# FFN of a decoder block by tiles of 128 tokens held stationary, rows turned by transposing DMAs

## The edit

The FFN is rewritten. It goes by 16 tiles of 128 tokens. After normalising, ScalarE rounds the rows to float16 (high) and GpSimd takes the rest (low); two DMAs on SP's queue turn each tile, one for each part. SP also issues the tile's load and the store, in this order:

```diff
+            def load(n):
+                if n >= NY:
+                    sp.wait_ge(stored[n % NY], 16 * (n // NY))
+                sp.dma_start(Y[:, n % NY, :], x2_d[n]).then_inc(y_loaded[n % NY], 16)
+
+            def turn(n):
+                sp.wait_ge(hi_ready, n + 1)
+                if n >= 3:
+                    sp.wait_ge(u_ready, n - 2)
+                sp.dma_start_transpose(hT[:, n % 3, 0], hp[:, n % 2, 0, :]).then_inc(ht_landed[n % 3], 16)
+                sp.wait_ge(lo_ready, n + 1)
+                sp.dma_start_transpose(hT[:, n % 3, 1], hp[:, n % 2, 1, :]).then_inc(ht_landed[n % 3], 16)
+
+            def store(n):
+                sp.wait_ge(fin_used, 4 * n + 4)
+                sp.dma_start(out_r[n], Y[:, n % NY, :]).then_inc(stored[n % NY], 16)
+
...
+            for n in range(4):
+                load(n)
+            turn(0)
+            turn(1)
+            for n in range(NTT + 2):
+                if n + 2 < NTT:
+                    turn(n + 2)
+                if n >= 2:
+                    store(n - 2)
+                if 1 <= n and n + 3 < NTT:
```

TensorE now holds a 128 x 128 piece of the turned tokens stationary and moves 512 columns of `Wu1` past it, and 128 or 64 of `Wq`; a matmul over 3 rows adds the bias `bu1`. The query comes out with tokens on the partitions and is turned back by one float32 transpose. The order of the work on TensorE:

```diff
+            def project(n, a, z):
+                if a == 0:
+                    pe.wait_ge(ht_landed[n % 3], 32 * (n // 3 + 1))
+                    if n >= 2:
+                        pe.wait_ge(gelu_ready, n - 1)
+                        pe.wait_ge(qT_ready, n - 1)
+                    if n >= 3:
+                        pe.wait_ge(low_ready, n - 2)
+                    nc.tensor.matmul(banks[n % 2], ones3[0:3, :], brow[0:3, :], start=True, stop=False)
+                q = banks[2 + n % 2]
+                for k in range(a, z):
+                    hi, lo = hT[:, n % 3, 0, k, :], hT[:, n % 3, 1, k, :]
+                    nc.tensor.matmul(banks[n % 2], hi, WT[:, 0, k, :], start=False, stop=False)
+                    nc.tensor.matmul(q[:, 0:2 * BOT], hi, WQT[:, k, :], start=k == 0, stop=False, skip_group_check=True)
+                    nc.tensor.matmul(banks[n % 2], hi, WT[:, 1, k, :], start=False, stop=False)
+                    nc.tensor.matmul(q[:, 0:BOT], lo, WQT[:, k, 0:BOT], start=False, stop=k == KC - 1,
+                                     skip_group_check=True)
+                    last = nc.tensor.matmul(banks[n % 2], lo, WT[:, 0, k, :], start=False, stop=k == KC - 1)
+                if z == KC:
+                    last.then_inc(u_ready, 1)
...
+            for n in range(NTT + 2):
+                if n < NTT:
+                    project(n, 0, 4)
+                if 1 <= n <= NTT:
+                    turn_query(n - 1)
+                if n < NTT:
+                    project(n, 4, 8)
+                if n >= 2:
+                    low_values(n - 2)
+                if 1 <= n <= NTT:
+                    slot_scores(n - 1)
+                if n < NTT:
+                    project(n, 8, 12)
+                if n >= 2:
+                    finish(n - 2, 0, 2)
+                if n < NTT:
+                    project(n, 12, KC)
+                if 1 <= n <= NTT:
+                    turn_weights(n - 1)
+                if n >= 2:
+                    finish(n - 2, 2, 4)
```

VectorE takes over the dot product with `Wu2` (before, on TensorE), and divides by the softmax's sum in the gate. Its order, and the normalising (`hs` is the normalised rows, `yh_ready` GpSimd's sum with the residual):

```diff
+            def normal_h(n):
+                dve.wait_ge(y_loaded[n % NY], 16 * (n // NY + 1))
+                if n >= 2:
+                    dve.wait_ge(yh_ready, n - 1)
+                ts(hs[:, n % 2, :], Y[:, n % NY, :], tab[:, 0, n:n + 1], tab[:, 1, n:n + 1], ALU.subtract, ALU.mult)\
+                    .then_inc(h_ready, 1)
...
+            for n in range(NTT + 2):
+                if 1 <= n <= NTT:
+                    add_query(n - 1)
+                    learned(n - 1)
+                if n >= 2:
+                    gate_middle(n - 2)
+                if n + 2 < NTT:
+                    normal_h(n + 2)
+                if n >= 2:
+                    low_low(n - 2)
+                if 1 <= n <= NTT:
+                    choose(n - 1)
+                if n >= 2:
+                    gate_out(n - 2)
+                    finish(n - 2)
```

ScalarE and GpSimd:

```diff
+            def high(n):
+                act.wait_ge(h_ready, n + 1)
+                if n >= 2:
+                    act.wait_ge(ht_landed[(n - 2) % 3], 32 * ((n - 2) // 3 + 1))
+                nc.scalar.activation(hp[:, n % 2, 0, :], hs[:, n % 2, :], ACT.Copy).then_inc(hi_ready, 1)
...
+            for n in range(NTT):
+                pool.wait_ge(hi_ready, n + 1)
+                if n >= 2:
+                    pool.wait_ge(ht_landed[(n - 2) % 3], 32 * ((n - 2) // 3 + 1))
+                pool.tensor_tensor(hp[:, n % 2, 1, :], hs[:, n % 2, :], hp[:, n % 2, 0, :], ALU.subtract)\
+                    .then_inc(lo_ready, 1)
+                pool.tensor_tensor(Y[:, n % NY, :], Y[:, n % NY, :], hs[:, n % 2, :], ALU.add).then_inc(yh_ready, 1)
```

The weights are laid out by depth on the host, so that the first stage no longer transposes them on TensorE; it splits each with one wide ScalarE and one wide VectorE instruction:

```diff
+    by_depth = lambda w, blocks: w.reshape(blocks, -1, KC, P).transpose(3, 0, 2, 1).reshape(P, -1)
+    laid["L0_ffn_Wu1"] = by_depth(laid["L0_ffn_Wu1"], 1)
+    laid["L0_ffn_Wq"] = by_depth(laid["L0_ffn_Wq"], 1)
+    laid["L0_ffn_Wvd"] = by_depth(laid["L0_ffn_Wvd"], 1)
+    laid["L0_ffn_aux_values"] = by_depth(laid["L0_ffn_aux_values"], SC)
+    laid["L0_ffn_Wvu"] = laid["L0_ffn_Wvu"].T
+    laid["L0_ffn_aux_keys"] = laid["L0_ffn_aux_keys"].T
+    laid["wr_turned"] = laid["L0_ffn_Wr"].T
```

More of the change, by code:

```diff
@@ L28 @@
 RSQRT_MAGIC = float(0x5F3759DF)
[L29 to L32, removed]
+FAR = -1.0e38
+NTT = B * NT
+NY = 6
+VALUE_LIFT = 512.0
+PICKED = 3.0e38
 PIECES = []
@@ L51 @@
 CTX_AFTER = {1: (0, 0), 2: (0, 1), 3: (0, 2), 4: (0, 3), 5: (1, 0), 6: (1, 1)}
-MOVES = [(s, 0, NT) for s in range(NS - 1)] + [(NS - 1, 0, 2 * TG), (NS - 1, 2 * TG, NT)]
+MOVES = [(s, 0, NT) for s in range(NS - 1)] + [(NS - 1, 0, NT // 2), (NS - 1, NT // 2, NT)]
 W_X = 0
@@ L288, in decoder_kernel @@
                                                       sem("low_ready"))
+        m1_scaled = sem("m1_scaled")
         fin_ready, fin_used = sem("fin_ready"), sem("fin_used")
-        stored = [sem(f"stored{q}") for q in range(4)]
+        stored = [sem(f"stored{q}") for q in range(NY)]
         dve_order, pool_order = sem("dve_order"), sem("pool_order")
-        N_SMALL = 16
+        N_SMALL = 14
         block = es.enter_context(nc.Block())
@@ L326, in _ @@
                           .then_inc(ctx_loaded[j % 2], 16)
[L328 to L338, removed]
+            def load(n):
[12 more added lines that the diff above has]
+                sp.dma_start(out_r[n], Y[:, n % NY, :]).then_inc(stored[n % NY], 16)
+            for i in range(len(MOVES)):
+                sp.wait_ge(x2_stored[i], 16 * B + 1)
+            for n in range(4):
[8 more added lines that the diff above has]
+                if 1 <= n and n + 3 < NTT:
+                    load(n + 3)
+            for q in range(NY):
+                sp.wait_ge(stored[q], 16 * len(range(q, NTT, NY)))
         @block.gpsimd
@@ L460, in _ @@
             for blk in range(6):
-                w = BOT if blk == 4 else P
-                kind = 0 if blk < 4 else blk - 3
-                for i in range(4):
-                    q = 4 * blk + i
-                    act.wait_ge(quad_ready, q + 1)
-                    dst = split[:, blk, 0].rearrange("p (k n) -> p k n", k=KC)[:, 4 * i:4 * i + 4, 0:w]
-                    nc.scalar.activation(dst, quad[q % 4][:, :, 0:w], ACT.Copy, scale=scl3[:, kind:kind + 1])\
-                        .then_inc(quad_hi, 1)
@@ L470, in _ @@
-            for blk in range(6, 11):
-                if blk >= 7:
-                    act.wait_ge(split_stored[blk - 7], 16)
-                for i in range(4):
-                    q = 4 * blk + i
-                    dst = wvdT if blk == 6 else avT[blk - 7]
-                    act.wait_ge(quad_ready, q + 1)
-                    nc.scalar.activation(dst[:, 4 * i:4 * i + 4, :], quad[q % 4], ACT.Copy).then_inc(quad_copied, 1)
-                if blk >= 8:
-                    value_map(blk - 8)
@@ L481, in _ @@
-            value_map(SC - 1)
+                if blk < 4:
+                    dst, src = split[:, blk, 0, :], wu_in[blk]
+                elif blk == 4:
+                    dst, src = split_q[:, :, 0, :], wq_in.rearrange("p (k n) -> p k n", k=KC)
+                else:
+                    dst, src = split[:, 5, 0, :], wvu_in
+                kind = 0 if blk < 4 else blk - 3
+                nc.scalar.activation(dst, src, ACT.Copy, scale=scl3[:, kind:kind + 1]).then_inc(part_hi, 1)
+            for s in range(SC):
+                act.wait_ge(m1_ready, s + 1)
+                nc.scalar.activation(m1[:, s, :], banks[4 + s % 2][:, 0:VB], ACT.Copy).then_inc(m1_copied, 1)
@@ new lines, in query_low, with gelu @@
+            def query_low(n):
+                act.wait_ge(u_ready, n + 1)
+                if n >= 1:
+                    act.wait_ge(qs_ready, n)
+                nc.scalar.activation(qlo, banks[2 + n % 2][:, BOT:2 * BOT], ACT.Copy).then_inc(qlo_copied, 1)
+            def gelu(n):
+                if n >= 2:
+                    act.wait_ge(lrn_ready, n - 1)
```

(205 more changed lines are left out.)

455 lines of the change are left out of this document (142 added, 313 removed).

## The computation

```python
def _L0_ffn_ref(hidden_states, Wq, Wr, aux_keys, aux_values, Wvd, Wvu, Wu1, bu1, Wu2, bu2, gate_w1, gate_bias, log_rel):
    # hidden_states = layernorm(x): (2, 1024, 2048); 512 slots, K = 8
    query = hidden_states @ Wq.T                                     # 64 wide
    rq = query @ Wr.T
    rk = aux_keys @ Wr.T
    router_scores = jnp.einsum('bsr,nr->bsn', rq, rk) / np.sqrt(RDIM) + log_rel
    top_scores, top_idx = jax.lax.top_k(router_scores, K)
    sel_keys = aux_keys[top_idx]
    attn = jnp.einsum('bsd,bskd->bsk', query, sel_keys) / np.sqrt(BOT) + log_rel[top_idx]
    w = jax.nn.softmax(attn, axis=-1)
    aux_out = jnp.einsum('bsk,bskh->bsh', w, aux_values[top_idx]) @ Wvd.T @ Wvu.T
    u = _uncertainty(hidden_states, Wu1, bu1, Wu2, bu2)              # log(1 + var), and gelu(h @ Wu1.T + bu1) @ Wu2.T, 512 wide
    u_norm = jnp.clip((u - TAU_LOW) / (TAU_HIGH - TAU_LOW), 0.0, 1.0)
    gate = jax.nn.sigmoid(gate_w1 * u_norm + gate_bias)
    gate = jnp.where(gate < EARLY_EXIT, 0.0, gate)
    return hidden_states + gate[..., None] * aux_out
```

## The kernel as it stood

| | |
|---|---|
| Time, median of 3 runs | 1289.42 us (1288.13 to 1291.47) |
| Span of the profiled execution (its own time is the span) | 1286.8 us |
| Busy PE / DVE / ACT / POOL | 1081.4 (84%) / 915.4 (71%) / 516.1 (40%) / 122.2 us (9%) |
| 1000 to 1100 us, within the FFN: PE / DVE / ACT / POOL | 97.68 / 58.78 / 30.54 / 20.56 us |
| Mean granted TensorE clock | 0.942 of full |
| Load of one tile's spilled rows, 1024 KB, to landing | 6.9 us |
| Store of one tile's result, 1024 KB, to landing | 3.9 us |

### Profiler output for the unedited kernel

One profiled execution on the slowest core, in us unless ns is written; L12 is line 12 of the kernel. 1 busy time (PEld: TensorE's weight loads), 2 busy tenths in 40 slices (PEclk: granted clock), 3 DMA queues, 4 the chain that ended last, 5 costly groups with the idle time before them and its releaser, 6 DMA issues.

```text
span 1286.8 us, 19995 instructions
## 1 busy us (share of the span) xinstructions
PE 1081.4 (84%) x7045; PEld 661.1 (51%) x7045; DVE 915.4 (71%) x1716; ACT 516.1 (40%) x695; POOL 122.2 (9%) x79
## 2 busy tenths in 40 slices
PE   1575999998698860799999779884899999999997
PEld 0473555554353320455554344332776777786774
DVE  3796778779889968687786988986555655646644
ACT  0436664664632102746556562210233233233321
POOL 0271000000000000000000000000603023112200
PEclk9787999999899985999999989997799999999999
DMA  9940000034025760000004313548212113111102
GB/s 269 387 174 1 2 1 1 1 99 164 11 76 200 262 232 7 1 1 1 1 1 147 115 52 112 199 172 310 82 51 109 80 74 130 65 65 65 65 34 98
DMA packets 48731, 126.08 MB, mean 98 GB/s; under 512 B 8640, under 2 KB 8640, under 8 KB 42308
## 3 DMA queue, kind: packets, MB, share of 16 engines
q1 hardware_dynamic: 28736, 72.88, 15.8%
q0 software_dynamic: 4384, 33.04, 6.6%
q10 hardware_dynamic: 15524, 19.05, 4.3%
HBM read 85.37 MB, written 39.59 MB: 97 GB/s over the span
## 4 chain that ended last, share of the span: by engine, by line
PE 51%; DVE 22%; issue 10%; ACT 8%; DMA 4%; ACTq 4%; DVEq 1%; SPq 0%
PE bank L832 15%; PE bank L741 11%; PE bank L727 10%; PE bank L774 7%; DVE arena L1055 3%; DMA arena<-in_ctx_dram 3%; ACT arena L525 3%; DVE arena L1122 2%; PE bank L712 2%; PE bank L823 2%; DVE arena L1327 2%; ACTq L443 2%; DVE arena L1170 1%; DVE arena L1174 1%; PE bank L840 1%
## 5 line engine op out<-in xcount | busy, mean ns | idle before, releaser
L774 PE MATMUL bank<-arena 128*128 128x512 bf16 x1024 | 232.4, 387 | 9.6 <-DVE arena L1170 9.6
L832 PE MATMUL bank<-arena 128*128 128x256 f16 (+1 forms) x1920 | 225.4, 274 | 1.1 <-ACT arena L604 0.4
L832 PEld LDWEIGHTS bank<-arena 128*128 128x128 f16 (+1 forms) x1920 | 191.8, 101 | 31.4 <-issue 9.3
L741 PE MATMUL bank<-arena 128*128 128x512 f16 x864 | 197.0, 379 | 9.8 <-DVE arena L1108 9.8
L727 PE MATMUL bank<-arena 128*128 128x512 f16 (+3 forms) x1152 | 197.6, 326 | 7.3 <-DVE arena L1089 6.2
L774 PEld LDWEIGHTS bank<-arena 128*128 128x128 bf16 x1024 | 99.8, 99 | 135.0 <-DVE arena L1170 15.2
L727 PEld LDWEIGHTS bank<-arena 128*128 128x128 f16 x1152 | 103.8, 98 | 98.1 <-DVE arena L1089 9.1
L741 PEld LDWEIGHTS bank<-arena 128*128 128x128 f16 x864 | 83.0, 98 | 106.8 <-DVE arena L1108 13.5
L1055 DVE BATCH_NORM_STATS2 arena<-arena 128x6 f32<-128x512 f32 x192 | 127.1, 689 | 8.8 <-issue 4.0
L525 ACT ACTIVATE arena<-arena 128x2048 f32<-128x2048 f32 x32 | 66.5, 2089 | 103.8 <-DVE arena L1055 62.8
L591 ACT ACTIVATE arena<-bank 128x512 f16<-128x512 f32 x64 | 38.1, 596 | 154.7 <-PE bank L823 98.0
(11 more groups left out here) (201 smaller groups left out, 1370.8 us busy)
## 6 DMA issues: line engine op xcount, KB each, us to landing
arena<-in_ctx_dram SPq DMA_DIRECT2D x32, 1024.0 KB, 5.2
arena<-x_spill POOLq DMA_DIRECT2D x16, 1024.0 KB, 6.9
out_dram<-arena SPq DMA_DIRECT2D x16, 1024.0 KB, 3.9
arena<-in_x_dram SPq DMA_DIRECT2D x6, 2048.0 KB, 15.8
x_spill<-arena ACTq DMA_DIRECT2D x6, 2048.0 KB, 7.3
arena<-in_L_ffn_Wu_dram SPq DMA_DIRECT2D x4, 1024.0 KB, 10.9
arena<-in_x_dram SPq DMA_DIRECT2D x4, 1024.0 KB, 12.1
wu_split<-arena POOLq DMA_DIRECT2D x4, 1024.0 KB, 12.2
```

Source lines behind the costliest of these rows:

```text
L741: last = nc.tensor.matmul(PO[t % 2], A[:, la, a:a + P], V[:, h % 2, s, lv, :], start=s == 0 and i == 0, stop=s == t and i == 2)
L774: last = nc.tensor.matmul(SB[t % 2], q1T[:, t, k, :], Q2[:, s % 2, k, :], start=k == 0, stop=k == KC - 1)
L832: last = nc.tensor.matmul(bank[0:m, 0:TG * P], w, hT[:, q, lh, k, :], start=k == 0 and i == 0, stop=k == KC - 1 and i == 2)
```

## Forecast, written ahead of the run

TensorE was taken to set the FFN's pace, a second loop nearly as long: 19.7 us a tile, 52 us less; fill 9 more, drain 3 more, first stage about 5 back; net about 45 less, 1245 us, range 1218 to 1315.

## Measured

Faster: a run takes 4.9% less time than it did.

| | before | after |
|---|---|---|
| Time, median of 4 runs | 1289.03 us (1288.13 to 1291.47) | 1228.83 us (1222.46 to 1241.65) |
| Ratio of the times, 95% interval | | 0.9505 (0.946 to 0.955) |
| Span of the profiled execution (its own time) | 1286.8 us | 1220.7 us (1222.46 us) |
| First FFN projection begins, its bias matmul aside | 911.5 us | 908.0 us |
| Step of the FFN for 128 tokens | 23.0 us | 18.6 us mean, 18.2 to 19.7 us |

The change is faster by 60 us in the medians; the two profiled spans differ by 66.1 us, because the profiled execution after is the fastest of its kernel.

What follows compares the result with a forecast made beforehand.

Steps and rivals of the forecast that it cites:

- three terms: Work leaving TensorE in the FFN, per 256 tokens: float32 row transposes 4.7 us, product with Wu2 2.3, half the query 2.7.
- Before the FFN: First stage, where PE, ACT and DVE passed small pieces to each other, should give back about 5 us.
- Fill: After the last spill lands, load, normalising, rounding and two DMA transposes in series: some 9 us more before the first projection.
- First to end of last projection: The FFN's 16 tiles at 19.7 us each take 315 us, 52 less.
- Drain: End of the FFN: draining two stages adds 3 us.
- The allowance on top: TensorE in the FFN: bias matmul and query matmuls too short to hide their weight loads add about 1 us.
- The second loop: FFN loop of store, load, normalising, choosing, exponential, turning weights and finishing: nearly as long as TensorE's, 19 to 20 us estimated.
- GpSimd "fits": GpSimd in the FFN: now two passes of 4.6 us a tile, which fits.
- The rival, a slow transposing DMA: FFN transposing DMAs at 14 us each, two a tile, make SP's queue the pace, near 1375 us; slower given 0.23.

## Looking back

### Why the prediction was right, and where it was off

**The main cause.** The FFN went from 23.0 to 18.6 us per 128 tokens because work left TensorE, which set the pace before (busy 97.7 of 100 us): the float32 transposes of the rows, the product with `Wu2` and half of the query's columns. With sixteen float32 transposes a tile put back on it, the time rose from 1224.1 to 1253.9 us. In a version with the load issued earlier and VectorE's waits for GpSimd taken away, TensorE is never idle (1218.6 us, 17.89 us a tile); stand-ins for all three terms that left it brought that version to 22.66 us a tile and 1294.6 us, against 1290.2 us before the change. Sixteen times the 4.77 us that they added to the step make the 76 us.

**By stages.** The spans differ by 66.1 us, where the prediction had 45:

| us | predicted | measured in the two traces |
|---|---|---|
| Before the FFN, to the issue of the last spill | -5 | -5.1 (885.2 to 880.1) |
| Fill, to the first projection | +9 | +1.6 (26.3 to 27.9) |
| First to end of last projection | -52 | -70.3 (354.8 to 284.4) |
| Drain | +3 | +7.7 (20.5 to 28.3) |

The bounds of the projections in the chains of waits: the first two lines are the first and the last of the kernel before, the third is what follows the last of the kernel after.

```profile
911.50 7.64 PE bank L832 x48
1260.90 5.36 PE bank L832 x48
1192.42 0.45 PE bank L852 x4
```

**Before the FFN: a hit that is partly luck.** The prediction expected the 5 us from the first stage, which no longer transposes weights on TensorE. The loop over the batches, behind that stage, begins its first matmuls at 107.5 us before and 104.5 us after, so 3.0 us came from there. The other 2.1 us arose in that loop, which the change leaves alone; in the seven traces that share its code the last spill is issued anywhere from 879.9 to 884.5 us.

**TensorE's three terms: right.** The prediction took 4.7 us per 256 tokens for the transposes; put back, they cost 4.6. It took 2.7 us less for the query. In the version where TensorE is never idle one of the 16 depths looks like this:

```profile
1051.54 0.38 PE L815 MATMUL bank<-arena 128*128 128x512 f16 x1
1051.75 0.22 PE L816 MATMUL bank<-arena 128*128 128x128 f16 x1
1051.81 0.38 PE L817 MATMUL bank<-arena 128*128 128x512 f16 x1
1052.03 0.19 PE L818 MATMUL bank<-arena 128*128 128x64 f16 x1
1052.05 0.38 PE L820 MATMUL bank<-arena 128*128 128x512 f16 x1
1052.27 0.38 PE L815 MATMUL bank<-arena 128*128 128x512 f16 x1
```

From start to start it takes 0.73 us, of which the two query matmuls (128 and 64 columns) are 0.08, so the query costs 2.6 us per 256 tokens where it was 5.36. The 2.3 us of the product with `Wu2` were not measured apart.

**The allowance on top: too large.** A microsecond a tile was added for the bias and for query matmuls too short to hide their weight loads, which made 19.1 us for TensorE. The bias matmul took about 0.3 us; the query's matmuls took 0.05 and 0.03 us between long neighbours, and no weight load showed. TensorE needs 17.9 us a tile.

**The second loop: there, and a little shorter; here the sum was mis-sized.** The prediction put a loop of store, load, normalising, choosing and finishing at 19 to 20 us and took 19.7 us a tile, so 52 us less over 16 tiles. That loop is the chain in the trace, at 18.2 to 19.7 us, mean 18.6. The 1.1 us between, times 16, are the 18 us by which the stage of the projections gained more than predicted (70.3 against 52). Both kernels' first and last steps hold less than a whole one; that shortens the stage by 12 us before and 13 us after, and cancels.

What the prediction did not see in this loop is a wait of VectorE for GpSimd, 2.3 us in each step: an instruction over 128 x 1 elements takes 2.44 us and ends with GpSimd's pass, where it takes 0.16 us clear of one. With the load issued a store earlier the time rose by 35 us, with the gate computed earlier by 28 us. In both, another VectorE instruction, a compare, slipped behind the start of GpSimd's pass and took 3.3 and 4.0 us instead of 0.43. Part of these losses is TensorE's clock, which in some steps was granted at 0.87 to 0.92 on average, instead of 1.00, behind TensorE's waits for the late results. With the load earlier and both instructions out of GpSimd's way the time was 1218.6 us, and TensorE leads. Taking the waits away with the load left in its place was not tried; by the rows that loop would be 18.2 less 2.3, some 15.9 us, an estimate, and TensorE's 17.9 would lead there too. In the changed kernel the compare begins 0.37 us ahead of the pass, so it stands just on the good side. Whether the spread of its times comes from there stays open.

**GpSimd "fits": half right.** The prediction put GpSimd's two passes a tile at nothing, because they fit into a step. They do, at 4.1 and 4.5 us, but their cost is not their own length; it falls on VectorE. The dot product with `Wu2` waited too, 1.32 us where it takes 0.69 clear of a pass, but outside the chain of waits.

**The fill: right in series, wrong in its start.** From the landing of the last spill to the first projection it is 22.3 us after and 11.9 before, 10.4 more, close to the 9 predicted. But the last spill itself landed after 5.6 us where it took 14.4, which gave 8.8 back. In the kernel before, four loads of the FFN's first two groups were issued from 883.4 us on, beside that spill (885.2 us); that they are why it took longer was not tried.

**The drain** was sized 5 us too small: two stages without projections to hide them.

**The rival, a slow transposing DMA,** would have made the kernel slower, near 1375 us. It needed some 14 us a transpose; the 32 transposes landed in 4.3 us each, and after the fill none stands in the chain of waits.

### What to carry to other kernels

When one engine is busy all through a loop, the time of work that leaves it can be read from its rows and comes through almost in full, until the next loop of waits is as long; work out that loop's length before counting on more. Once a step is that tight, look for short VectorE instructions that last microseconds and end with a GpSimd pass: move them, or give them one operand from PSUM (here both were done at once). A reordering that shortens one wait can push another instruction into such a pass, so judge it by the trace of the whole step.

### What the runs showed of the hardware that was not expected

- A VectorE product over 128 x 1 elements, both inputs in SBUF, took 2.44 us during a GpSimd pass and 0.16 us outside; a `tensor_scalar` of 128 x 512 from SBUF to SBUF took 3.3 to 4.0 us when it began inside a pass, 0.43 us when it began 0.37 us ahead of one. Inside a pass a `tensor_tensor` with one operand in PSUM took 0.69 us, a `tensor_reduce` of 128 x 512 from SBUF 0.69 us and a `tensor_scalar` over 128 x 1 elements 0.13 us; none of them waited.
- A transposing DMA of 128 x 2048 two-byte elements within SBUF landed 4.3 us after its issue, less than a plain load of twice the bytes (6.9 us).
- At a granted clock of 1.00, between matmuls of 512 columns, one of 128 columns cost 0.05 us and one of 64 columns 0.03 us, each with its own weight load.
